# A graph layer on one core: the lower tiles of two symmetric matrices by transposing DMA in 16-bit planes instead of TensorE transposes

## The chip, the cores and the metric

The kernel runs on one core of one Trainium2 chip. The metric is the device time of one execution in microseconds (us). The core has five engines that run their own instruction streams and wait for each other through semaphores: TensorE (PE; its weight loads are PEld), VectorE (DVE), ScalarE (ACT), GpSimd (POOL) and SyncE (SP), which here issues every DMA. Sixteen DMA engines move what SP issues, in the order of one queue.

## What is computed

For each of 8 batches of 1024 tokens with 512 features:

```
h   = relu(layernorm(x))
z_l = h @ W_lang.T ;  z_g = h @ W_grav.T ;  v = h @ W_V.T
A_l = max(zn @ zn.T, 0),  zn = z_l / |z_l|         # zero on the diagonal
A_g = exp(-|z_g[n] - z_g[m]|**2 / (2 sigma**2))      # zero on the diagonal
K   = w * rownorm(A_l * adj) + (1-w) * rownorm(A_g * adj)
out = x + (K @ v) @ W_O.T
```

`adj` is a 1024 x 1024 mask of zeros and ones, the same for all batches, and not symmetric; `A_l` and `A_g` are symmetric before it is applied. `rownorm` divides a row by its sum.

## The kernel before

The 1024 tokens are T = 8 tiles of P = 128 rows. A product with f16 operands is done as three passes over high and low halves (`PASSES`), so each of the four 128-wide slices of the contraction takes three matmuls. W_V and W_O are multiplied into one matrix at the start.

**Symmetric matrices.** Of A_l (m = L) and A_g (m = G) only the diagonal tiles and the tiles above them are computed, with the `off` pieces: row i, from tile j, n tiles wide, 20 of them a batch. They lie in `tri` (f32, SBUF), row after row; `tri_at(m, i, j, n)` finds them. DVE finishes each piece from PSUM (`finish`), ACT applies the exponential to a row of G (`exp_row`). The tiles left of the diagonal in row i are the transposes of tiles (j, i) with j < i. Here PE makes them: `raws(m, i)` transposes i tiles of f32 into one of three PSUM banks `raw_bank`, 28 tiles for each of the two matrices, 56 a batch.

**A row of K.** `mask(b, i, m, last)` on DVE reads these transposes from PSUM (L747) and the rest of the row from `tri` (L752), multiplies with row i of `adjm`, writes the row to `masked(m, i)` and accumulates its sum; with m = G it also works out the two factors `wr` (L761). ACT scales row i of L by its factor (`scale_language`, L616), DVE adds G's row (`combine`, L766), ACT writes the high half (`high_row`, L612) and DVE the low half (`low_row`, L771). SP transposes both halves by DMA into `KT_of[i % 3]` (`transposes`, L399; each of 8 blocks of 128 columns). PE multiplies with v: `aggregate(i)`, 24 matmuls of 512 columns, into `kv_bank`, a single PSUM bank in all batches but the last. DVE adds x in `xr` (L876), and SP stores it (`store`, L361) and loads the next `xr` (`next_xr`, L350).

**The adjacency.** All 4 MB are loaded once into `adjm` (32 KB a partition, L380); POOL clears the eight diagonal tiles (L477).

**The order.** Every engine's stream is written out by hand. A batch begins with the diagonal products, the v products and the `off` pieces; the masks of rows 0 and 1 lie among these (`MASK_AT`). Then comes a loop over steps s = 0 to 8. In step s PE computes z products 2s and 2s + 1 of the next batch (12 matmuls of 512 columns each), between them the transposes of row s + 2, and then the product of row s - 1. DVE in step s does the low half of row s, the low halves of the two z products, the masks and the combination of row s + 2, and the output of row s - 1. ACT in step s does the high half of row s, the high halves of the z products and the scaling of row s + 2. SP in step s stores row s - 2, issues the two KT transposes of row s, and loads `xr` for a later row. The z, v, diagonal and `off` pieces take turns in four ring banks of PSUM. The last batch has no z products to do, runs its masks three rows ahead and has an order of its own. POOL does small steps of the layernorm of the next batch during the v and `off` parts and nothing after them.

## Time and profile before

| | us |
|---|---|
| median of 3 runs | 1312.25 (1312.0 to 1313.79) |
| the profiled execution | 1311.74 |
| its span in the trace | 1310.0 |
| PE busy | 1290.1 (98%) |
| DVE busy | 802.6 (61%) |
| ACT busy | 431.5 (33%) |
| POOL busy | 112.7 (9%) |
| DMA queue of SP | 34.9% of 16 engines |

The granted TensorE clock is full throughout. An engine's busy time says how much work it has. Whether that work is in the way is seen in what the other engines wait for and, in a timeline, in whether there is idle time between its instructions. Matmuls overlap in the records, so the price of one is read from the starts of its neighbours and not from its duration.

### The profile page before, as it was taken

How to read it: one execution, taken by the hardware profiler on the slowest of the kernel's cores; microseconds unless marked ns; L12 is line 12 of the kernel's file. 1: busy time of each engine (PE TensorE's matmuls, PEld its weight loads, DVE VectorE, ACT ScalarE, POOL GpSimd, SP SyncE). 2: the span in 40 equal slices, each digit the busy share in tenths (PEclk: the TensorE clock that was granted, in tenths of full speed). 3: DMA queues.
4: the chain of work that ended last, by engine and by line, in shares of the span. 5: the costliest groups of instructions: out<-in, count | busy, mean ns of one | idle time of the engine just before them, and what ended most of it. 6: DMA issues, size and time to landing. Idle time of an engine off the chain costs nothing.

```text
span 1310.0 us, 20256 instructions
## 1 busy us (share of the span) xinstructions
PE 1290.1 (98%) x7995; PEld 709.0 (54%) x7995; DVE 802.6 (61%) x2134; ACT 431.5 (33%) x703; POOL 112.7 (9%) x353
## 2 busy tenths in 40 slices
PE   7999999999999999999999999999999999999998
PEld 4465554655546555556556465564554655546554
DVE  5456774467735676366862677536775367743685
ACT  4344331343214332152331533215332253322231
POOL 4212000210002000030000300012000120000000
PEclk9999999999999999999999999999999999999999
DMA  8014154332444234341434404434043241440036
GB/s 335 3 35 95 33 97 105 90 65 46 105 91 114 33 65 97 100 110 17 88 88 115 97 17 81 97 97 97 17 102 91 82 98 33 97 97 33 17 65 161
DMA packets 225422, 108.28 MB, mean 83 GB/s; under 512 B 197680, under 2 KB 197680, under 8 KB 225328
## 3 DMA queue, kind: packets, MB, share of 16 engines
q1 hardware_dynamic: 225328, 106.99, 34.9%
q8 instruction: 63, 1.03, 0.3%
q14 instruction: 31, 0.25, 0.1%
HBM read 41.94 MB, written 16.78 MB: 45 GB/s over the span
## 4 chain that ended last, share of the span: by engine, by line
PE 84%; DVE 7%; ACT 4%; POOL 2%; issue 1%; DMA 1%; SPq 0%; DVEq 0%
PE bank L903 57%; PE bank L1047 23%; PE bank L890 3%; DVE v L648 1%; ACT KT L502 1%; DVE stats L662 1%; POOL ln L455 1%; DMA tri<-in_L_gnn_W_lang_dram 1%; DVE kn L654 1%; ACT v L497 1%; ACT mask_l L616 1%; DVE mask_g L781 1%; POOL ln L458 0%; ACT tri L557 0%; POOL ln L457 0%
## 5 line engine op out<-in xcount | busy, mean ns | idle before, releaser
L903 PE MATMUL bank<-zT 128*128 128x128 f16 (+3 forms) x3456 | 381.2, 272 | 0.0
L903 PE MATMUL bank<-hT,W 128*128 128x512 f16 x1536 | 349.1, 379 | 0.0
L903 PEld LDWEIGHTS bank<-zT 128*128 128x128 f16 x3456 | 258.5, 98 | 119.9
L1047 PE MATMUL bank<-v,KT 128*128 128x512 f16 x1152 | 256.1, 379 | 0.0
L903 PEld LDWEIGHTS bank<-hT,W 128*128 128x128 f16 x1536 | 150.0, 98 | 168.5 <-issue 0.6
L1047 PEld LDWEIGHTS bank<-v,KT 128*128 128x128 f16 x1152 | 112.7, 98 | 129.0 <-issue 0.3
L903 PE MATMUL bank<-W,hT 128*128 128x512 f16 x768 | 170.4, 379 | 3.8 <-ACT rows L576 3.8
L497 ACT ACTIVATE zT<-bank 128x512 f16<-128x512 f32 x128 | 75.2, 593 | 293.0 <-PE bank L903 293.0
L648 DVE TENSOR_TENSOR zT<-bank,zT 128x512 f16<-128x512 f32 x128 | 88.3, 690 | 123.1 <-ACT zT L497 123.0
L809 DVE SCALAR_TENSOR_TENSOR tri<-bank,col,rows 128x512 f32<-128x512 f32 (+3 forms) x160 | 93.6, 589 | 78.5 <-PE bank L903 77.4
L616 ACT ACTIVATE mask_l<-mask_l,wr 128x1024 f32<-128x1024 f32 x64 | 73.5, 1148 | 170.6 <-DVE wr L761 170.6
L903 PEld LDWEIGHTS bank<-W,hT 128*128 128x128 f16 x768 | 73.6, 98 | 88.6 <-ACT rows L576 5.0
L766 DVE SCALAR_TENSOR_TENSOR mask_l<-mask_g,wr,mask_l 128x1024 f32<-128x1024 f32 x64 | 82.2, 1284 | 52.1 <-ACT mask_l L616 51.4
L625 ACT ACTIVATE tri<-tri,beta 128x1024 f32<-128x1024 f32 (+3 forms) x64 | 49.6, 775 | 189.7 <-DVE tri L809 189.6
L876 DVE SCALAR_TENSOR_TENSOR xr<-bank,vun,xr 128x512 f32<-128x512 f32 x64 | 47.9, 749 | 93.3 <-PE bank L1047 85.0
L482 POOL TENSOR_TENSOR nrm<-sq,half_pos 128x8 f32<-128x8 f32 x8 | 13.2, 1645 | 942.2 <-DVE mask_l L781 942.2
L1047 PE MATMUL bank<-v,rows 128*128 128x512 f16 x384 | 85.5, 379 | 1.1 <-DVE xr L876 1.1
L890 PE MATMUL bank<-ident,tri 128*128 128x128 f32 x496 | 72.8, 277 | 8.4 <-DMA tri<-in_L_gnn_W_O_dram 6.3
L890 PEld LDWEIGHTS bank<-ident,tri 128*128 128x128 f32 x496 | 61.7, 143 | 28.2 <-issue 6.6
L648 DVE TENSOR_TENSOR v<-bank,v 128x512 f16<-128x512 f32 x64 | 44.2, 691 | 49.0 <-ACT v L497 48.7
L502 ACT ACTIVATE KT<-KT,ln 128x512 f32<-128x512 f32 x56 | 45.5, 812 | 52.1 <-POOL ln L460 51.5
L1047 PEld LDWEIGHTS bank<-v,rows 128*128 128x128 f16 x384 | 37.5, 98 | 44.9 <-DVE xr L876 1.6
(102 smaller groups left out, 905.7 us busy)
## 6 DMA issues: line engine op xcount, KB each, us to landing
xr<-in_x_dram SPq DMA_DIRECT2D x64, 256.0 KB, 2.9
out_dram<-xr SPq DMA_DIRECT2D x64, 256.0 KB, 2.2
KT<-in_x_dram SPq DMA_DIRECT2D x56, 256.0 KB, 3.2
adjm<-in_adj_dram SPq DMA_DIRECT2D x1, 4096.0 KB, 21.1
v<-in_x_dram SPq DMA_DIRECT2D x4, 512.0 KB, 12.1
tri<-in_L_gnn_W_O_dram SPq DMA_DIRECT2D x1, 1024.0 KB, 5.4
tri<-in_L_gnn_W_V_dram SPq DMA_DIRECT2D x1, 1024.0 KB, 8.4
tri<-in_L_gnn_W_lang_dram SPq DMA_DIRECT2D x1, 1024.0 KB, 11.3
```

Source lines behind the costliest of these rows:

```text
L482: nc.gpsimd.tensor_tensor(nrm[:, :], sq[:, L, :], half_pos[:, :], ALU.pow).then_inc(nrm_ready, 1)
L497: nc.scalar.activation(split_target(kind, k, HI), split_source(kind, where), ACT.Copy).then_inc(hi_ready[kind], 1)
L502: nc.scalar.activation(t, t, ACT.Relu, bias=ln[:, i, 3:4], scale=ln[:, i, 1:2]).then_inc(h_ready, 1)
L616: nc.scalar.activation(masked(L, i), masked(L, i), ACT.Copy, scale=wr[:, i % 2, L:L + 1]).then_inc(lscaled, 1)
L625: nc.scalar.activation(t, t, ACT.Exp, scale=beta[:, 0:1]).then_inc(exp_ready, 1)
L648: nc.vector.tensor_tensor(split_target(kind, k, LO), split_source(kind, where), split_target(kind, k, HI), ALU.subtract).then_inc(lo_ready ...
L766: nc.vector.scalar_tensor_tensor(masked(L, i), masked(G, i), wr[:, i % 2, G:G + 1], masked(L, i), ALU.mult, ALU.add).then_inc(k_ready, 1)
L809: return nc.vector.scalar_tensor_tensor(tri_at(m, i, j, n), src, col[:, m, i:i + 1], rows[:, m, j * P:(j + n) * P], op, op)
L876: nc.vector.scalar_tensor_tensor(xr[:, i % 2, :], product_bank(i, last)[:, :], vun[:, 0:1], xr[:, i % 2, :], ALU.mult, ALU.add).then_inc(o ...
L890: return nc.tensor.transpose(dst, src, ident[:, :])
L903: last = nc.tensor.matmul(dst, lhs(pl), rhs(pr), start=at == 0, stop=at == n - 1)
L1047: last = nc.tensor.matmul(product_bank(i, last_batch)[:, :], KT_of[i % KN][:, pl, j, :], v[:, pr, j, :], start=at == 0, stop=at == T * len ...
```

## The change

In all batches but the last the lower tiles no longer go through PE.

- `tri` is laid out so that the tiles (0..3, i) of a column have equal distance (`tile_at`). POOL copies column i above the diagonal into `plane[m]`, as two planes of 16 bits: the low words of the f32 numbers of i tiles, then the high words (`split_planes`). It is one instruction for i up to 4 and one more for each tile beyond.
- SP transposes the 2i blocks of 128 columns by DMA into `planeT[m]` (`transpose_planes`). There is one buffer for each of the two matrices.
- ACT writes the transposed planes back as words of `masked(m, i)` (`merge_planes`), which is then the f32 row left of the diagonal. In step s it merges row s + 3, ahead of the scaling of row s + 2.
- DVE masks this part in place, with one instruction for each matrix instead of one for each piece.
- `adjm` holds two rows (`AB = 2`) instead of eight. Each row of the adjacency is loaded again in each batch (`load_adj`), when the row two before it is masked (`wr_ready`), and POOL clears its diagonal tile before it makes the planes of the same row (`clear_diagonal`).
- The three PSUM banks that are free by this go to the row products, which use four in turn.

The last batch keeps PE's transposes and its two product banks.

The diff, cut to its core:

```diff
@@ -126,11 +131,13 @@
+    MERGE_AT = {6: (L, 1), 8: (G, 1), 14: (L, 2), 16: (G, 2)}
...
+    AB = 2
@@ -147,17 +154,20 @@
+        product_banks = {False: [kv_bank] + raw_bank[::-1], True: [kv_bank, raw_bank[2]]}
...
-        adjm = sb("adjm", [P, T, N])
+        adjm = sb("adjm", [P, AB, N])
...
-        tri = sb("tri", [P, 2, ROW_AT[T] * P])
+        tri = sb("tri", [P, 2, TILES * P])
+        plane = sb("plane", [P, 2, 2 * (T - 1) * P], U16)
+        planeT = sb("planeT", [P, 2, 2 * (T - 1) * P], U16)
@@ -254,6 +267,27 @@
+        def adj_turn(b, i):
+            return (b * T + i) % AB, (b * T + i) // AB + 1
+        def planes_of(buffer, m, i):
+            return buffer[:, m, 0:2 * i * P].rearrange("p (w j n) -> p w j n", w=2, j=i)
+        def halves(ap):
+            return ap.rearrange("p j (n w) -> p w j n", w=2)
+        def column(m, i):
+            t = tri[:, m, :].bitcast(U16).rearrange("p (t f) -> p t f", t=TILES)
+            n = min(i, T // 2)
+            groups = [(0, n, halves(t[:, i:i + T * (n - 1) + 1:T, :]))]
+            for j in range(T // 2, i):
+                groups.append((j, 1, halves(t[:, tile_at(j, i):tile_at(j, i) + 1, :])))
+            return groups
@@ -306,11 +340,11 @@
-            return raw_bank[2] if last and i % 2 == 1 else kv_bank
+            return product_banks[last][i % len(product_banks[last])]
...
-            at = (ROW_AT[i] + j - i) * P
+            at = tile_at(i, j) * P
@@ -377,7 +411,15 @@
-            sp.dma_start(adjm[:, :, :], adj.rearrange("(t p) m -> p t m", p=P)).then_inc(adj_loaded, 16)
+            def load_adj(b, i):
+                n, turn = adj_turn(b, i)
+                if turn > 1:
+                    sp.wait_ge(wr_ready, b * T + i - AB + 1)
+                sp.dma_start(adjm[:, n, :], adj[i % T * P:(i % T + 1) * P, :]).then_inc(adj_loaded[n], 16)
+            for i in range(AB):
+                load_adj(0, i)
@@ -407,15 +449,40 @@
+                def transpose_planes(m, i):
+                    if i > 1:
+                        sp.wait_ge(merged[m], nth(T - 1, b, i - 2))
+                    sp.wait_ge(planes_ready[m], nth(T - 1, b, i - 1))
+                    sp.sem_inc(plane_begun, 1)
+                    sp.dma_start_transpose(planeT[:, m, 0:2 * i * P].rearrange("p (c n) -> p c n", n=P),
+                                           plane[:, m, 0:2 * i * P]).then_inc(plane_landed[m], 16)
+                for i in range(AB, 2 * AB):
+                    if not last:
+                        for m in (L, G):
+                            transpose_planes(m, i - 1)
+                    load_adj(b, i)
+                if not last:
+                    for m in (L, G):
+                        transpose_planes(m, 3)
...
+                    if last:
+                        for i in {2: (4, 5), 3: (6,), 4: (7,)}.get(s, ()):
+                            load_adj(b, i)
...
+                    if not last and s + 2 * AB < T + AB:
+                        load_adj(b, s + 2 * AB)
+                    if not last and s + 4 < T:
+                        for m in (L, G):
+                            transpose_planes(m, s + 4)
@@ -471,11 +538,28 @@
-            pool.wait_ge(adj_loaded, 16)
-            for i in range(T):
-                d = adjm[:, i, i * P:(i + 1) * P]
+            def clear_diagonal(b, i):
+                n, turn = adj_turn(b, i)
+                pool.wait_ge(adj_loaded[n], 16 * turn)
+                d = adjm[:, n, i % T * P:(i % T + 1) * P]
...
-                                        pattern=[[-1, P]], channel_multiplier=1).then_inc(adj_ready, 1)
+                                        pattern=[[-1, P]], channel_multiplier=1).then_inc(adj_ready[n], 1)
+            for i in range(AB):
+                clear_diagonal(0, i)
+            def split_planes(b, m, i):
+                if i > 1:
+                    pool.wait_ge(plane_landed[m], 16 * nth(T - 1, b, i - 2))
+                if m == L:
+                    pool.wait_ge(off_done, nth(OFF, b, off_piece(L, i - 1, i)))
+                else:
+                    pool.wait_ge(exp_ready, nth(T, b, i - 1))
+                for j, n, words in column(m, i):
+                    ins = nc.gpsimd.tensor_copy(planes_of(plane, m, i)[:, :, j:j + n, :], words)
+                ins.then_inc(planes_ready[m], 1)
@@ -484,6 +568,11 @@
+                for i in range(AB, T if last else T + AB):
+                    if not last and i <= T:
+                        for m in (L, G):
+                            split_planes(b, m, i - 1)
+                    clear_diagonal(b, i)
@@ -580,6 +669,8 @@
+                    if kind == "off" and k in MERGE_AT and not last:
+                        merge_planes(b, *MERGE_AT[k])
@@ -598,6 +689,9 @@
+                    if s + 3 < T and not last:
+                        for m in (L, G):
+                            merge_planes(b, m, s + 3)
@@ -610,6 +704,16 @@
+            def merge_planes(b, m, i):
+                act.wait_ge(plane_landed[m], 16 * nth(T - 1, b, i - 1))
+                if m == L and i > 2:
+                    act.wait_ge(k_split, nth(T, b, i - 3))
+                if m == G and i > 1:
+                    act.wait_ge(k_ready, nth(T, b, i - 2))
+                nc.scalar.activation(halves(masked(m, i)[:, 0:i * P].bitcast(U16).rearrange("p (j f) -> p j f", j=i)),
+                                     planes_of(planeT, m, i), ACT.Copy).then_inc(merged[m], 1)
@@ -739,18 +841,26 @@
+                turn = adj_turn(b, i)
+                if m == L:
+                    dve.wait_ge(adj_ready[turn[0]], turn[1])
+                row = adjm[:, turn[0], :]
...
+                if i > 0 and not last:
+                    dve.wait_ge(merged[m], nth(T - 1, b, i - 1))
+                    nc.vector.scalar_tensor_tensor(masked(m, i)[:, 0:i * P], masked(m, i)[:, 0:i * P], scalar,
+                                                   row[:, 0:i * P], op, ALU.mult, accum_out=part[:, i, m, 0:1])
...
-                    if (pm, pi) == (m, i):
-                        dve.wait_ge(raw_full, nth(RAW, b, piece))
+                    if (pm, pi) == (m, i) and last:
+                        dve.wait_ge(raw_full, piece + 1)
...
-                                                       adjm[:, i, j * P:(j + n) * P], op, ALU.mult,
+                                                       row[:, j * P:(j + n) * P], op, ALU.mult,
...
-                                                     adjm[:, i, i * P:N], op, ALU.mult, accum_out=part[:, i, m, 2:3])
+                                                     row[:, i * P:N], op, ALU.mult, accum_out=part[:, i, m, 2:3])
@@ -982,7 +1092,7 @@
-                                pe.wait_ge(raw_masked, nth(RAW, b, before))
+                                pe.wait_ge(raw_masked, before + 1)
@@ -1021,7 +1131,7 @@
-                        if k == RAW1_AT:
+                        if k == RAW1_AT and last_batch:
@@ -1035,7 +1145,7 @@
-                    turns = 2 if last_batch else 1
+                    turns = len(product_banks[last_batch])
@@ -1056,11 +1166,11 @@
-                        if s + ahead < T:
+                        if s + ahead < T and last_batch:
...
-                    if s + ahead < T:
+                    if s + ahead < T and last_batch:
```

PE, in the loop of a batch, before (`hT,W` is a z product, `ident,tri` transposes, `v,KT` a row product):

```order
L903 MATMUL bank<-hT,W 128x512 x12
L890 MATMUL bank<-ident,tri 128x128 x2
L903 MATMUL bank<-hT,W 128x512 x12
L890 MATMUL bank<-ident,tri 128x128 x3
L903 MATMUL bank<-hT,W 128x512 x12
L890 MATMUL bank<-ident,tri 128x128 x3
L1047 MATMUL bank<-v,KT 128x512 x24
L903 MATMUL bank<-hT,W 128x512 x12
```

The same place after the change:

```order
L1013 MATMUL bank<-hT,W 128x512 x48
L1157 MATMUL bank<-v,KT 128x512 x24
L1013 MATMUL bank<-hT,W 128x512 x24
L1157 MATMUL bank<-v,KT 128x512 x24
L1013 MATMUL bank<-hT,W 128x512 x24
```

The transposes between the z products are gone; z products and row products follow each other directly.

SP, before, from the KT transposes of row 1 to those of row 3 (each line of a pair is the high or the low half):

```order
L399 DMA_TRANSPOSE KT<-rows 128x8x128 [waits k_hi]
L399 DMA_TRANSPOSE KT<-rows 128x8x128 [waits k_split]
L361 DMA out_dram<-xr 128x512 [waits out_ready]
L399 DMA_TRANSPOSE rows<-kn 128x8x128 [waits k_hi]
L399 DMA_TRANSPOSE rows<-kn 128x8x128 [waits k_split]
L350 DMA xr<-in_x_dram 128x512 [waits stored0]
L361 DMA out_dram<-xr 128x512 [waits out_ready]
L399 DMA_TRANSPOSE KT<-rows 128x8x128 [waits k_hi]
L399 DMA_TRANSPOSE KT<-rows 128x8x128 [waits k_split]
```

And after the change, from the KT transposes of row 1 to the plane transposes of row 6:

```order
L441 DMA_TRANSPOSE KT<-rows 128x8x128 [waits k_hi]
L441 DMA_TRANSPOSE KT<-rows 128x8x128 [waits k_split]
L419 DMA adjm<-in_adj_dram 128x1024 [waits wr_ready]
L458 DMA_TRANSPOSE planeT<-plane 128x10x128 [waits merged0,planes_ready0]
L458 DMA_TRANSPOSE planeT<-plane 128x10x128 [waits merged1,planes_ready1]
L395 DMA out_dram<-xr 128x512 [waits out_ready]
L441 DMA_TRANSPOSE rows<-kn 128x8x128 [waits k_hi]
L441 DMA_TRANSPOSE rows<-kn 128x8x128 [waits k_split]
L384 DMA xr<-in_x_dram 128x512 [waits stored0]
L419 DMA adjm<-in_adj_dram 128x1024 [waits wr_ready]
L458 DMA_TRANSPOSE planeT<-plane 128x12x128 [waits merged0,planes_ready0]
L458 DMA_TRANSPOSE planeT<-plane 128x12x128 [waits merged1,planes_ready1]
```

Between the KT pairs of rows 1 and 2 now stand the load of adjacency row 5 and the transposes of row 5's planes, with waits for POOL (`planes_ready`) and ACT (`merged`).

ACT, before, in two steps of the loop:

```order
L497 ACTIVATE zT<-bank 128x512 [waits z_full] x2
L616 ACTIVATE mask_l<-mask_l,wr 128x1024 [waits wr_ready]
L612 ACTIVATE rows<-mask_l 128x1024 [waits k_ready]
L497 ACTIVATE zT<-bank 128x512 [waits z_full] x2
L616 ACTIVATE mask_l<-mask_l,wr 128x1024 [waits wr_ready]
```

And after the change:

```order
L586 ACTIVATE zT<-bank 128x512 [waits z_full] x2
L715 ACTIVATE mask_l<-planeT 128x2x384 [waits k_split,plane_landed0]
L715 ACTIVATE mask_g<-planeT 128x2x384 [waits k_ready,plane_landed1]
L720 ACTIVATE mask_l<-mask_l,wr 128x1024 [waits wr_ready]
L706 ACTIVATE rows<-mask_l 128x1024 [waits k_ready]
L586 ACTIVATE zT<-bank 128x512 [waits z_full] x2
L715 ACTIVATE mask_l<-planeT 128x2x512 [waits k_split,plane_landed0]
L715 ACTIVATE mask_g<-planeT 128x2x512 [waits k_ready,plane_landed1]
L720 ACTIVATE mask_l<-mask_l,wr 128x1024 [waits wr_ready]
```

Two merges of the next row but one's planes stand ahead of each scaling, and wait for the landing of both.

## Rows read from the trace of the kernel before

**Rows 1.** The page's busy table: busy us, share of the span, instructions.
```profile
PE 1290.1 (98%) x7995; PEld 709.0 (54%) x7995; DVE 802.6 (61%) x2134; ACT 431.5 (33%) x703; POOL 112.7 (9%) x353
```

**Rows 2.** Waits of PE: engine, line, awaited: us in total, times, longest.
```profile
PE bank L903 <- ACT rows L576: 3.8, 7, 0.5
...
PE bank L1047 <- DVE xr L876: 1.1, 1, 1.1
```

**Rows 3.** Timeline of PE over one batch: start, duration, engine, line, operation, count.
```profile
551.43 10.88 PE L903 MATMUL bank<-zT 128*128 128x128 f16 x192
...
621.19 2.75 PE L903 MATMUL bank<-hT,W 128*128 128x512 f16 x12
623.78 0.38 PE L890 MATMUL bank<-ident,tri 128*128 128x128 f32 x2
624.00 2.75 PE L903 MATMUL bank<-hT,W 128*128 128x512 f16 x12
...
674.76 0.93 PE L890 MATMUL bank<-ident,tri 128*128 128x128 f32 x7
675.53 2.75 PE L903 MATMUL bank<-hT,W 128*128 128x512 f16 x12
...
709.96 10.21 PE L903 MATMUL bank<-zT 128*128 128x128 f16 x180
```

**Rows 4.** The page's costliest groups: count, busy us, mean ns, idle time before.
```profile
L616 ACT ACTIVATE mask_l<-mask_l,wr 128x1024 f32<-128x1024 f32 x64 | 73.5, 1148 | 170.6 <-DVE wr L761 170.6
...
L890 PE MATMUL bank<-ident,tri 128*128 128x128 f32 x496 | 72.8, 277 | 8.4 <-DMA tri<-in_L_gnn_W_O_dram 6.3
```

**Rows 5.** Timeline, all engines, of step 0 of the same batch.
```profile
630.55 0.16 DVE L761 TENSOR_TENSOR wr<-deg,wk 128x2 f32<-128x2 f32 x1
630.74 1.15 ACT L616 ACTIVATE mask_l<-mask_l,wr 128x1024 f32<-128x1024 f32 x1 [3.36 <-DVE wr L761]
...
631.92 1.28 DVE L766 SCALAR_TENSOR_TENSOR mask_l<-mask_g,wr,mask_l 128x1024 f32<-128x1024 f32 x1 [1.22 <-ACT mask_l L616]
```

**Rows 6.** Timeline of SP's queue in the same batch: issue times of DMAs.
```profile
622.22 2.62 SPq L399 DMA_TRANSPOSE KT<-kn  x2
...
641.97 0.35 SPq L361 DMA_DIRECT2D out_dram<-xr  x1
...
645.14 0.57 SPq L350 DMA_DIRECT2D xr<-in_x_dram  x1
```

**Rows 7.** DMA view: count, KB each, median us from issue to landing.
```profile
xr<-in_x_dram SPq DMA_DIRECT2D x64, 256.0 KB, 2.9
...
adjm<-in_adj_dram SPq DMA_DIRECT2D x1, 4096.0 KB, 21.1
...
KT<-kn SPq DMA_TRANSPOSE x48, 3.2
```

**Rows 8.** Windows: busy time of each engine, granted clock, DMA share, GB/s.
```profile
10.00:15.00 5.00, 4.52 (x11) 2.16 (x12) 2.87 (x7) 1.15 (x3) 2.48 (x10) 1.00 1.05 390
623.00:626.10 3.10, 3.10 (x17) 1.53 (x16) 3.06 (x8) 1.39 (x3) 0.00 (x0) 1.00 0.87 168
```

**Rows 9.** Groups of POOL by form: count, busy us, mean ns, idle before.
```profile
L471 POOL TENSOR_SCALAR_AFFINE_SELECT spread<-spread 128x2048 bf16<-128x2048 bf16 x3 | 6.0, 2006 | 0.8 <-POOL spread L471 0.5 <-POOL spread L468 0.2
L477 POOL TENSOR_SCALAR_AFFINE_SELECT adjm<-adjm 128x128 f32<-128x128 f32 x8 | 2.0, 293 | 0.0
```

**Rows 10.** Timeline, all engines, where POOL and DVE overlap, at two places.
```profile
29.77 1.80 POOL L468 MEMSET spread<- 128x2048 bf16 x1
30.46 1.19 DVE L687 COPY wide<-wmax 128x128 f32<-128x128 f32 x1
...
573.95 0.68 DVE L654 TENSOR_TENSOR kn<-KT,kn 128x512 f16<-128x512 f32 x1
574.03 0.64 POOL L458 TENSOR_TENSOR ln<-ln,h_scale_neg 128x1 f32<-128x1 f32 x1
```

More of the change, by code:

```diff
@@ L31 @@
 I32 = mybir.dt.int32
+U16 = mybir.dt.uint16
 ALU = mybir.AluOpType
@@ L55, in gnn_kernel, with tile_at @@
     ZT = 2 * KC * HALF
-    ROW_AT = [sum(T - r for r in range(i)) for i in range(T + 1)]
+    TILES = T * (T + 1) // 2
+    def tile_at(i, j):
+        return T * i + j if i < T // 2 else T * T - (T + 1) * i + j
     off_pieces = []
@@ L215, in gnn_kernel @@
         w_loaded = [sem(f"w_loaded{i}") for i in range(4)]
-        adj_loaded, gs_loaded = sem("adj_loaded"), sem("gs_loaded")
+        adj_loaded, adj_ready = [sem(f"adj_loaded{i}") for i in range(AB)], [sem(f"adj_ready{i}") for i in range(AB)]
+        gs_loaded = sem("gs_loaded")
         spread_step = sem("spread_step")
-        consts_ready, ident_ready, adj_ready = sem("consts_ready"), sem("ident_ready"), sem("adj_ready")
+        consts_ready, ident_ready = sem("consts_ready"), sem("ident_ready")
         wmax_ready, wide_ready, mx_full = sem("wmax_ready"), sem("wide_ready"), sem("mx_full")
@@ L237, in gnn_kernel @@
         corner_done, exp_ready = sem("corner_done"), sem("exp_ready")
+        planes_ready, plane_landed = [sem(f"planes_ready{m}") for m in (L, G)], [sem(f"plane_landed{m}") for m in (L, G)]
+        plane_begun, merged = sem("plane_begun"), [sem(f"merged{m}") for m in (L, G)]
         raw_full, raw_masked = sem("raw_full"), sem("raw_masked")
@@ L732, in _ @@
             link(nc.vector.tensor_scalar_mul(vun[:, :], wun[:, 2:3], 1.0 / K_SCALE))
-            dve.wait_ge(adj_ready, T)
             link(nc.vector.memset(part[:, :, :, :], 0.0))
```

## The prediction

> **What bounds the kernel now.** Read the page's busy table first: TensorE (PE) is busy 1290.1 of 1310.0 us, VectorE (DVE) 802.6 [rows 1]. The view of waits then shows that PE's waits for other engines inside the batches are small: 3.8 us for copied rows, 1.1 us for the product bank [rows 2]. PE's timeline of one batch gives 158.5 us from one batch's first diagonal product (551.43) to the next one's (709.96), with nothing empty in the loop [rows 3]. So PE's own work sets the time; taking work from it pays only while everyone else still delivers within PE's new pace.
>
> **What leaves PE.** In seven of eight batches 56 transposes go, 392 in all. The group view says 277 ns each [rows 4], but matmuls overlap: two of them move the next product by 624.00 - 623.78 = 0.22 us, seven by 675.53 - 674.76 = 0.77 us [rows 3], so one costs 0.11 us. 56 x 0.11 = 6.2 us a batch, 43 us over seven. The four product banks free at most the 1.1 us wait [rows 2]; I count nothing.
> The Trainium skill (TensorE: Matmul & The Clock Gate, Part 4: PE-mode transpose) gives about 275 ns for a transpose within a kernel. The group's mean agrees as a duration; taken as the price it would give 392 x 0.275 = 108 us. The start-to-start rows contradict that, so it gets no chance of its own.
>
> **What the loop allows.** Without the transposes a step of the loop is two z products (623.78 - 621.19 = 2.59 us each [rows 3]) and one row product, twice as long: 10.36 us. Count from the start of z product 0. The product of row 4 then starts after twelve z and four row products: 12 x 2.59 + 4 x 5.18 = 51.8 us. KT of row 4 must have landed by then.
>
> **What replaces them, and in which queue.** SP is one queue in order, and it now holds, between the KT transposes of row s and those of row s+1: the load of adjacency row s+4, and the plane transposes of row s+4, which wait for POOL's parts. POOL makes those parts only after it has cleared the diagonal of that same adjacency row, so after the load has landed. That makes a serial loop: load, clear, split L, transpose planes L and G, store, KT transposes, xr load, next load. Behind a waiting SP stand the KT transposes, and PE waits for these. The terms for one turn with row i (i = 4 to 7):
> - Load of 512 KB: 256 KB land in 2.9 us [rows 7], 256 KB more at 390 GB/s [rows 8] are 0.7: 3.6 us. Ends: 2.9 and, queued behind the KT transposes' 0.87 x 3.1 = 2.7 us of all DMA engines [rows 8], 6.3.
> - Clear: 0.3 us [rows 9].
> - Split L, 256 x i elements of 16 bits. No row shows a 16-bit strided copy on POOL. The nearest, a one-input select, takes 293 ns for 128 elements and 2006 for 2048 [rows 9]: 0.89 ns an element and 0.18 us an instruction. With one instruction up to i = 4, then 2, 3, 4: 1.1, 1.5, 1.9, 2.3 us. Ends: half (elements of half the bytes) and double. G's split hides behind SP's issue of L.
> - Issue of two plane transposes of 2i blocks: two KT transposes of 8 blocks take 2.62 us [rows 6], 0.16 a block: 2.6, 3.2, 3.9, 4.6 us. Lower end: 2.6 whatever the size.
> - KT pair 2.6; store 0.35 from i = 5; xr load 0.57 before the loads of i = 6, 7 [rows 6], with 0.6 of DMA queue behind it.
> Turns: 10.2, 11.5, 13.8, 14.9 = 50.4 us. The first load waits for wr of row 2, which ends at 630.55 + 0.16, 9.5 us after z product 0 began [rows 3, 5]; the last KT lands 3.2 - 1.3 = 1.9 us after its issue ends [rows 6, 7]. Sum 61.8: PE waits 10.0 us a batch, against 6.2 saved: +3.8, times seven +27 us.
>
> **The shared port.** A POOL multiply that takes 0.19 us took 0.64 when a DVE subtraction with two SBUF inputs began just before it (573.95 for 0.68; it ended with it) [rows 10]. In the loop DVE's masks, combine and low part, all with two SBUF inputs, hold about 4.8 of 10.4 us (four of 1.2 us; the combine is 1.28 [rows 5]), 46%. POOL has 1 + 2(i - 3) instructions a turn, 24 over the four; each waits on average 0.46 x half of a 0.9 us operation = 0.2 us: 4.8 us a batch, 34 us over seven. Ends: nothing, and 0.9 each. I take 0.2.
> The Trainium skill (SBUF — State Buffer, Who interferes with whom) says that a DVE instruction with two SBUF inputs and a POOL instruction that reads SBUF exclude each other, whichever starts second waiting. The trace agrees for POOL's side (0.64).
>
> **What costs nothing, and why.** ScalarE gets 14 merges a batch, 14336 elements; at 1148 ns for 1024 [rows 4] that is 16 us of its 150, most beside PE. But they stand ahead of the scale: the merges of row s+3 must end before row s+2 is scaled, then combined (at once after the scale, 630.74 to 631.92 [rows 5]). For row 7: G's planes land about with KT of row 4; merge 2.0, scale 1.15, combine 1.3, out 0.7, low part 1.2, KT issue and landing 4.5 make 10.9 us, against the 10.36 of a step: no more than 0.5 us late, so row 4's stall is the batch's, and later rows have no planes. DVE's mask sources change from PSUM to SBUF at the same element counts: nothing. Streaming adds 4 MB a batch, in the turns above. At the start 1 MB instead of 4 is loaded behind the weights; the long load landed in 21.1 us [rows 7], before its first reader: nothing. The last batch keeps PE's transposes; its row 7 is loaded one DVE step ahead of its mask: nothing, with 2 us of cover.
>
> **Forecast.** 1311.74 (the profiled run; the median is 1312.25, the same) - 43 + 70 + 34 = 1373 us. The 70 is seven times 10.0.
>
> **Rivals.**
> A. The loop keeps pace: the faster side. With the low ends the turns are 2.9 + 0.3 + (0.55, 0.75, 0.95, 1.15) + 2.6 + 2.6, and stores and xr loads 2.2 in all: 39.2. With 9.5 and 1.9 that is 50.6, under 51.8: no wait, 1311.7 - 43 = 1269. It decides from 4 turns of 10.1 us on average. For it: each low end alone is possible, and PE is full today. Against: it needs all at once; the plane transposes alone move 24 blocks a turn at i = 6, and eight already take 1.35 us of all 16 engines [rows 8]. Partly true, it gives 1269 to 1309.
> B. DVE is held too, or POOL's copy is slower. A DVE copy that overlapped a POOL memset took 1.19 us [rows 10]; so DVE, 24 times behind splits of up to 1.1 us, loses another 4.8 us a batch where SP then waits for wr: 1407. By the skill's rule of exclusion just named the same would follow. With POOL at twice the time an element, both splits outlast SP's issue: 2 x split - issue adds 1.5, 1.8, 2.0, 2.2 = 7.5 us a batch, 52 us: 1425.
> C. Gain and waits cancel: 1312. A wait of 6.2 us a batch; a narrow band of the terms.
> That the change doesn't take the transposes from PE is excluded by the order of instructions.
>
> **Chances.** Forecast, 1335 to 1390: 0.43. B, above: 0.30. A: 0.18. C: 0.04. Waits a little over the gain, 1315 to 1335: 0.05. So faster 0.18, same 0.04, slower 0.78, where 0.2% is about what a measurement can tell from no change. The range 1290 to 1430 leaves out the full form of A (0.11) and the tail of B (0.08).
>
> **What would show it.** PE's timeline with idle time ahead of the products of rows 1 to 4, released by SP's KT transposes, about 10 to 15 us a batch, and none ahead of rows 5 to 7. SP: adjacency load to first plane transpose of i = 7 about 6.5 us. POOL's copies of 1024 elements near 1.1 us, some longer. ScalarE idle ahead of the merges, released by the planes' landing. The transposes' 43 us gone whatever else. It is wrong if SP reaches the KT transposes within 10 us a turn, if POOL's copy runs at half the rate I took, or if PE's longest wait lies elsewhere.

## The result, and the profile after

The changed kernel takes 1398.97 us (median of four runs, 1396.93 to 1399.86) against 1312.12 before (1311.98 to 1313.79): 1.065 times the time before, 95% interval 1.0638 to 1.0663. The forecast was 1373 us, slower, with a range up to 1430. The profiled execution has a span of 1396.5 us.

The page of the changed kernel, to be held against [rows 1]. The last row is the granted clock of TensorE in 40 slices, which was 9 throughout before.

```profile
span 1396.5 us, 20019 instructions
...
PE 1296.0 (93%) x7603; PEld 672.3 (48%) x7603; DVE 839.6 (60%) x2050; ACT 548.7 (39%) x801; POOL 292.2 (21%) x591
...
PEclk9999989999899998999989999899998999999999
```

PE has 392 instructions fewer, and yet its busy time has not fallen (1290.1 before). The clock falls below 9 in six of the slices, about once in every batch with planes. That is where the busy time comes from: in the kernel with POOL's split first (below), whose clock stays at 9, the same 7603 matmuls are busy for 1248.2 us. The waits of PE inside the batches are these (they answer to [rows 2]; the columns are the engine and line, what was awaited, us in total, times, longest):

```profile
PE bank L1157 <- DMA KT<-kn: 30.8, 8, 4.6
PE bank L1157 <- DMA KT<-rows: 25.7, 14, 3.9
PE bank L1157 <- DMA rows<-kn: 24.5, 7, 3.9
```

All three lines are one thing: the row product (L1157) waits for the transposed row KT, whose buffers lie partly in `KT` and partly in `rows`. Together they are 81.0 us, 11.6 for each of the seven batches with planes. PE's timeline of one batch shows where (it answers to [rows 3]):

```profile
589.58 10.88 PE L1013 MATMUL bank<-zT 128*128 128x128 f16 x192
...
659.12 10.52 PE L1013 MATMUL bank<-hT,W 128*128 128x512 f16 x48
669.48 5.34 PE L1157 MATMUL bank<-v,KT 128*128 128x512 f16 x24
...
680.76 5.35 PE L1157 MATMUL bank<-v,KT 128*128 128x512 f16 x24 [0.76 <-DMA KT<-rows]
...
695.22 8.19 PE L1157 MATMUL bank<-v,rows 128*128 128x512 f16 x24 [3.93 <-DMA rows<-kn]
...
710.65 7.04 PE L1157 MATMUL bank<-v,KT 128*128 128x512 f16 x24 [2.06 <-DMA KT<-rows]
...
727.42 7.45 PE L1157 MATMUL bank<-v,KT 128*128 128x512 f16 x24 [4.55 <-DMA KT<-kn]
...
739.89 5.34 PE L1157 MATMUL bank<-v,rows 128*128 128x512 f16 x24
...
760.61 9.60 PE L1013 MATMUL bank<-zT 128*128 128x128 f16 x169
```

The batch takes 760.61 - 589.58 = 171.0 us, 12.5 more than the 158.5 before. The batches are not quite alike: from the first one's diagonal products (78.20) to the seventh one's (1101.88) they take 170.6 on average, 12.1 more than before, and seven times that is 85 us, nearly the whole loss of 87. The rest lies ahead of the first batch, which began at 75.83 before and at 78.20 here; that start lies near 76 or near 78 in the profiles of the other kernels too (76.18 with POOL's split first, 78.27 with the adjacency resident), so it isn't due to the change. Products of rows 1 to 4 wait, those of rows 5 to 7 don't. The products of rows 2, 3 and 4 are also longer than 5.34 us. The windows around row 2's product say why (columns as in [rows 8]):

```profile
691.00:695.00 4.00, 0.30 (x2) 0.00 (x0) 0.82 (x1) 3.60 (x5) 0.00 (x0) 0.90 0.93 189
695.00:701.00 6.00, 5.78 (x14) 2.09 (x15) 6.00 (x12) 1.05 (x3) 3.22 (x4) 0.50 0.36 122
701.00:709.00 8.00, 7.59 (x35) 3.22 (x33) 1.91 (x6) 3.50 (x2) 2.32 (x4) 1.00 0.83 170
```

PE was empty for 3.9 us, at the end of which the clock fell, and then worked for about 6 us at a granted clock of 0.50, which is the 1.2 GHz level. The Trainium skill (TensorE: Matmul & The Clock Gate, Part 1: The HAM clock gate) names these two levels and says that an idle TensorE falls to the lower one; this trace agrees.

SP's queue in the same batch (it answers to [rows 6]): the turn of row 4, and that of row 7.

```profile
668.67 0.33 SPq L419 DMA_DIRECT2D adjm<-in_adj_dram  x1
673.50 2.61 SPq L458 DMA_TRANSPOSE planeT<-plane  x2
676.22 2.65 SPq L441 DMA_TRANSPOSE KT<-rows  x2
678.92 0.57 SPq L419 DMA_DIRECT2D adjm<-in_adj_dram  x1
...
709.44 0.44 SPq L419 DMA_DIRECT2D adjm<-in_adj_dram  x1
716.79 4.51 SPq L458 DMA_TRANSPOSE planeT<-plane  x2
721.35 1.10 SPq L395 DMA_DIRECT2D out_dram<-xr  x1
722.56 2.72 SPq L441 DMA_TRANSPOSE KT<-kn  x2
```

From the issue of a load to that of its planes SP gets nothing else out, for 4.8 us in the first turn and 7.35 in the last. From the load at 668.67 to the end of the KT pair of row 4 at 725.28 are 56.6 us, four turns where PE's pace allows 10.4 each. The waits of SP's queue name whom it awaits in that time (us in total, times, longest):

```profile
SPq L457 <- POOL plane L561: 264.5, 69, 7.6
```

### The profile page after: what moved, and what is told of

It is laid out like the page before. It is cut to its first block, busy times and chain, and to the rows that moved or that the text cites. A ratio compares the mean times of both kernels' runs of the same rounds, so it can differ in the third digit from the quotient of the medians.

```text
span 1396.5 us, 20019 instructions
## 1 busy us (share of the span) xinstructions
PE 1296.0 (93%) x7603; PEld 672.3 (48%) x7603; DVE 839.6 (60%) x2050; ACT 548.7 (39%) x801; POOL 292.2 (21%) x591
## 4 chain that ended last, share of the span: by engine, by line
PE 39%; issue 34%; POOL 13%; DVE 6%; ACT 4%; DMA 2%; SPq 2%; POOLq 0%; DVEq 0%
PE bank L1013 24%; PE bank L1157 13%; POOL plane L561 10%; DMA KT<-kn 2%; DVE v L752 1%; ACT KT L591 1%; DVE stats L766 1%; PE bank L1059 1%; POOL ln L522 1%; SPq L458 1%; PE bank L1000 1%; SPq L441 1%; ACT v L586 1%; DVE kn L758 1%; ACT tri L729 1%
## 5 line engine op out<-in xcount | busy, mean ns | idle before, releaser
L1013 PE MATMUL bank<-hT,W 128*128 128x512 f16 x1536 | 341.1, 379 | 0.0
L1157 PE MATMUL bank<-v,KT 128*128 128x512 f16 x1152 | 282.5, 406 | 56.6 <-DMA KT<-kn 30.8
L1157 PEld LDWEIGHTS bank<-v,KT 128*128 128x128 f16 x1152 | 117.4, 103 | 216.9 <-issue 68.9
L546 POOL TENSOR_SCALAR_AFFINE_SELECT adjm<-adjm 128x128 f32<-128x128 f32 x64 | 32.7, 511 | 649.1 <-DMA adjm<-in_adj_dram 649.1
L561 POOL COPY plane<-tri 128x256 uint16<-128x256 uint16 (+3 forms) x182 | 150.8, 866 | 41.8 <-ACT tri L729 38.9
L715 ACT ACTIVATE mask_l<-planeT 128x256 uint16<-128x256 uint16 (+6 forms) x49 | 66.0, 1347 | 203.7 <-DMA planeT<-plane 203.7
L586 ACT ACTIVATE zT<-bank 128x512 f16<-128x512 f32 x128 | 71.5, 585 | 148.1 <-PE bank L1013 147.8
L1157 PE MATMUL bank<-v,rows 128*128 128x512 f16 x384 | 101.0, 428 | 25.1 <-DMA rows<-kn 24.5
L1157 PEld LDWEIGHTS bank<-v,rows 128*128 128x128 f16 x384 | 40.8, 108 | 83.8 <-DMA rows<-kn 28.0
L715 ACT ACTIVATE mask_g<-planeT 128x256 uint16<-128x256 uint16 (+6 forms) x49 | 65.5, 1338 | 15.1 <-DMA planeT<-plane 14.7
```

Of the source, the lines that this page charges most:

```text
L546: nc.gpsimd.affine_select(out=d, in_=d, compare_op=ALU.not_equal, fill=0.0, base=0, pattern=[[-1, P]], channel_multiplier=1).then_inc(adj_ ...
L561: ins = nc.gpsimd.tensor_copy(planes_of(plane, m, i)[:, :, j:j + n, :], words)
L586: nc.scalar.activation(split_target(kind, k, HI), split_source(kind, where), ACT.Copy).then_inc(hi_ready[kind], 1)
L715: nc.scalar.activation(halves(masked(m, i)[:, 0:i * P].bitcast(U16).rearrange("p (j f) -> p j f", j=i)), planes_of(planeT, m, i), ACT.Copy ...
L1013: last = nc.tensor.matmul(dst, lhs(pl), rhs(pr), start=at == 0, stop=at == n - 1)
L1157: last = nc.tensor.matmul(product_bank(i, last_batch)[:, :], KT_of[i % KN][:, pl, j, :], v[:, pr, j, :], start=at == 0, stop=at == T * len ...
```

## The experiments

Twelve kernels were run. The kernel before, run beside each group on the same chip, had medians of 1312.1 to 1314.0 us.

**Split ahead of clear.** The last row read above makes POOL's split the suspect, and POOL splits row i only after it has cleared the diagonal of adjacency row i. The two have nothing to do with each other; only their order on POOL ties them.

```
-                for i in range(AB, T if last else T + AB):
-                    if not last and i <= T:
-                        for m in (L, G):
-                            split_planes(b, m, i - 1)
-                    clear_diagonal(b, i)
+                if not last:
+                    for m in (L, G):
+                        split_planes(b, m, 1)
+                for i in range(AB, T if last else T + AB):
+                    if not last and i < T:
+                        for m in (L, G):
+                            split_planes(b, m, i)
+                    clear_diagonal(b, i)
```

> POOL splits row i into planes before it clears the diagonal of adjacency row i, instead of after; nothing else differs from the changed kernel. Theory (the serial loop on SP): the load and the clear leave the loop (3.8 + 0.5 us a turn), and the split of row i runs while SP issues the KT transposes, so a turn of the four falls from 14.1 us on average below the 10.4 of PE's step. PE waits at most 2 us a batch: 1270 to 1290 us. Rival 1 (ScalarE's merges ahead of the scale set the wait): their place is unchanged, so 1380 or more. Rival 2 (what costs the time is DVE held by POOL's copies at the shared port): the same 24 copies of the same size, so 1350 to 1399.

Measured: 1272.12 us, 0.9684 of before (0.9671 to 0.9697), inside the expected range. Both rivals fall. POOL makes as many copies (L561) at nearly the same durations as in the changed kernel, and ScalarE's merges stand in the same place. VectorE, too, is busy for as long (837.0 us against 839.6), so what POOL's copies cost it isn't what the changed kernel loses. SP's queue of this kernel, rows 4 and 5:

```profile
615.05 0.33 SPq L419 DMA_DIRECT2D adjm<-in_adj_dram  x1
615.50 3.17 SPq L458 DMA_TRANSPOSE planeT<-plane  x2
618.78 2.62 SPq L441 DMA_TRANSPOSE KT<-rows  x2
624.06 0.33 SPq L419 DMA_DIRECT2D adjm<-in_adj_dram  x1
624.52 4.05 SPq L458 DMA_TRANSPOSE planeT<-plane  x2
```

The planes go out 0.45 us after the load is issued, not 4.8, and SP's wait for POOL falls from 264.5 us to this:

```profile
SPq L457 <- POOL plane L561: 14.3, 7, 2.2
```

**The load two rows earlier.** The same knot, cut at another place: four row buffers, POOL's order left as it was.

```
-    AB = 2
+    AB = 4
...
-                    if not last and s + 2 * AB < T + AB:
-                        load_adj(b, s + 2 * AB)
+                    if not last and s + 6 < T + AB:
+                        load_adj(b, s + 6)
```

> From the changed kernel: four row buffers for the streamed adjacency instead of two, and each load issued two rows earlier (that of row s+6 in step s). POOL still clears row i before it splits row i, SP still has the planes ahead of KT. Theory (the serial loop needs the load in it): the row has long landed when POOL comes to it, so POOL splits as soon as the planes before have landed, and PE waits at most 2 us a batch: 1270 to 1290 us. Rival (what is slow is POOL's clear and split themselves, or SP's planes ahead of KT, and the load is beside the point): 1340 or more.

Measured: 1272.16 us (0.9676 to 0.9711 of before). With the load out of the loop, POOL's order doesn't matter.

**No load and no clear in the batches.** The adjacency stays in SBUF as 16-bit numbers, loaded once over POOL's own queue.

```
-        adjm = sb("adjm", [P, AB, N])
+        adjm = sb("adjm", [P, T, N], BF16)
...
+            nc.gpsimd.dma_start(adjm[:, :, :], adj.rearrange("(t p) m -> p t m", p=P)).then_inc(adj_loaded[0], 16)
```

> The whole adjacency is kept in SBUF for all batches, as bf16 (its values are 0 and 1), loaded and cleared once in the head; no load and no clear in the batches. Planes, splits, merges and product banks as in the changed kernel. Theory (serial loop): turns of split, planes and KT only, about 10 us at most, and the split can start as soon as the planes before have landed: 1265 to 1285 us. Rival 1 (merges ahead of the scale): 1380 or more. Rival 2 (port): 1350 to 1399. Rival 3 (the bytes of the streaming contend with the transposes at the DMA engines): this falls here as the theory says, but the run with streaming alone tells it apart.

Measured: 1270.08 us, 0.9671 of before (0.9658 to 0.9685), the fastest kernel here, though by 2 us only. The edit also changes the type of the adjacency, so these 2 us have no single cause. Two batches' first diagonal products, from PE's timeline:

```profile
535.69 10.88 PE L1007 MATMUL bank<-zT 128*128 128x128 f16 x192
...
688.12 10.88 PE L1007 MATMUL bank<-zT 128*128 128x128 f16 x192
```

A batch takes 152.4 us, 6.1 less than before.

**Streaming alone, in the kernel before.**

```
-        adjm = sb("adjm", [P, T, N])
+        adjm = sb("adjm", [P, AB, N])
...
+                    if not last and s + 2 * AB < T + AB:
+                        load_adj(b, s + 2 * AB)
```

> The kernel before (PE transposes, one product bank) with nothing but the adjacency streamed through two row buffers in every batch, loaded and cleared where the changed kernel does it. Theory: SP isn't held by anything, the loads land before their masks: 1312 us, within 3. Rival 3 (the 4 MB a batch contend with the transposes and xr loads at the DMA engines, or the clears hold DVE): 1325 or more.

Measured: 1313.86 us against 1313.96, ratio 1.000 (0.9992 to 1.0009). The streaming costs nothing by itself; it becomes dear as a link in the loop. This kernel has PE's transposes and the resident one doesn't, and neither waits for KT: (1313.9 - 1270.1) / 392 = 0.11 us for a transpose.

**Short splits.** What POOL's time in the loop is worth:

```
-                    ins = nc.gpsimd.tensor_copy(planes_of(plane, m, i)[:, :, j:j + n, :], words)
+                    ins = nc.gpsimd.tensor_copy(planes_of(plane, m, i)[:, :, j, 0:16], zeros[:, :, :])
```

> Each of POOL's copies moves only 2x16 zeros per partition, whatever the row: as many instructions, in the same places and with the same waits, next to no time on POOL. The planes hold no data, so the lower tiles of A are left out of the computation. The loads, the clears, the plane transposes at full size and the merges stay. Theory: the splits' 11.6 us (6.8 undisturbed and 4.8 of port) leave the four turns, 56.5 becomes 45: KT of row 4 lands at 9.6 + 45 + 2.1 = 56.7 after z product 0 against 51.8, PE waits 5 us and saves 6.2 in a batch: 1300 to 1320 us. Rival 1 (merges): 1380 or more. Rival 2 (DVE held at the port costs beyond SP's loop): below 1290.

Measured: 1346.33 us, 53 less than the changed kernel, but 26 above the upper end of what I expected. Product 4 begins 60.6 us after z product 0, not 56.7. The four turns lost 7.5 us, not 11.6: I had taken out the waits at the port with the bytes, but a short copy waits too, once for each instruction. POOL's timeline of this kernel, row 7:

```profile
682.98 0.29 POOL L549 TENSOR_SCALAR_AFFINE_SELECT adjm<-adjm 128x128 f32<-128x128 f32 x1 [10.42 <-DMA adjm<-in_adj_dram]
683.22 2.97 POOL L564 COPY plane<-zeros 128x32 uint16<-128x32 uint16 x8
```

Eight copies of 32 elements take 2.97 us, 0.37 each, where the shortest of the 182 took 0.20. And the granted clock fell in this kernel too: product 4 took 7.84 us. With 60.6 - 51.8 = 8.8 of wait, 2.5 for the slow product and 6.2 saved, seven batches give 1312 + 36 = 1348, against 1346 measured.

**One copy a split.** As many bytes in fewer instructions:

```
-                for j, n, words in column(m, i):
-                    ins = nc.gpsimd.tensor_copy(planes_of(plane, m, i)[:, :, j:j + n, :], words)
+                t = tri[:, m, :].bitcast(U16).rearrange("p (t f) -> p t f", t=TILES)
+                nc.gpsimd.tensor_copy(planes_of(plane, m, i), halves(t[:, 1:1 + i, :]))
```

> From the changed kernel: each split of POOL is one instruction of the same size (2 x i x 128 elements of 16 bits) that reads i tiles of A's first row instead of the tiles of column i, which take 1 to 4 instructions. The planes so hold the wrong tiles; all else stays. In the four turns there are 1 + 2 = 3 instructions on POOL instead of 3, 5, 7 and 9. Theory (POOL waits for the shared port once for each instruction, 0.2 to 0.35 us): L's splits lose 6 instructions with 0.12 us of their own each and a wait of 0.2 to 0.35: 2 to 3 us a batch, 1378 to 1385 us. Rival (the port holds POOL in proportion to the bytes): the own 0.7 us alone, 1394 us.

Measured: 1368.71 us, 30 less than the changed kernel, more than the theory's 14 to 21 (and far from the rival's 5). In the traces, the four stretches from load to planes fall from 26.8 to 23.7 us, by about the 2 to 3 us expected. Beside that, those from planes to the end of KT fall from 28.4 to 27.1: G's split had outlasted SP's issue of L's planes, which I had taken as hidden. The port's other side is in the groups by form of VectorE, first of this kernel, then of the one with short splits:

```profile
L861 DVE SCALAR_TENSOR_TENSOR mask_l<-tri,adjm 128x256 f32<-128x256 f32 x8 | 13.6, 1703 | 0.0
```

```profile
L865 DVE SCALAR_TENSOR_TENSOR mask_l<-tri,adjm 128x256 f32<-128x256 f32 x8 | 3.4, 431 | 0.0
```

A mask of 256 elements takes 1.70 us beside long copies, and 0.43 beside very short ones. So VectorE is held too, as the Trainium skill says (SBUF — State Buffer, Who interferes with whom: whichever of the two starts second is blocked). Yet this kernel is faster than the changed one: this holding isn't on its longest path.

**KT ahead of the planes.**

```
+                    if not last and 0 < s and s + 3 < T:
+                        for m in (L, G):
+                            transpose_planes(m, s + 3)
                     if not last and s + 2 * AB < T + AB:
                         load_adj(b, s + 2 * AB)
-                    if not last and s + 4 < T:
-                        for m in (L, G):
-                            transpose_planes(m, s + 4)
```

> From the changed kernel: SP issues the plane transposes of row s+3 in step s, behind the KT transposes and the xr load and ahead of the adjacency load of row s+4, where the changed kernel issues those of row s+4 behind that load. So KT of row s+1 is no longer queued behind planes that wait for the load, the clear and the split. Theory: the loop over load, clear and split is cut, but the planes of row s+3 now start only after KT of row s, and ScalarE merges them (2.1 to 4.4 us for both) ahead of the scale of row s+2 and of the high part of row s+1: for row 7 issue 4.6, landing 2, G's merge 2.2, scale 1.1, high part 1.0, with KT 2.7 and xr 0.6 ahead make 14 us against PE's 10.4. So less time than the changed kernel, still more than before: 1345 to 1375 us. Rival (SP's queue order alone is the cause): 1270 to 1290. Rival (order on SP does not matter, the port does): 1390 or more.

Measured: 1371.11 us (1.043 to 1.0465 of before), as expected. The loop is cut, and another has taken its place. ScalarE's timeline, step 4 of a batch (the idle time in front of the merge is in brackets):

```profile
708.24 2.21 ACT L715 ACTIVATE mask_l<-planeT 128x1792 uint16<-128x1792 uint16 x1 [9.83 <-DMA planeT<-plane]
710.32 2.19 ACT L715 ACTIVATE mask_g<-planeT 128x1792 uint16<-128x1792 uint16 x1
712.37 1.13 ACT L720 ACTIVATE mask_l<-mask_l,wr 128x1024 f32<-128x1024 f32 x1
713.39 1.05 ACT L706 ACTIVATE rows<-mask_l 128x1024 f16<-128x1024 f32 x1
```

Merge, merge, scale, then the high part of row 5 that the next KT transposes need.

**The scale ahead of the merges**, alone and with KT ahead of the planes.

```
+                    if s + ahead < T:
+                        scale_language(b, s + ahead)
                     if s + 3 < T and not last:
                         for m in (L, G):
                             merge_planes(b, m, s + 3)
-                    if s + ahead < T:
-                        scale_language(b, s + ahead)
```

> From the changed kernel: ScalarE scales row s+2 before it merges the planes of row s+3, not after. Theory (serial loop on SP): ScalarE's merges are not what PE's longest waits hang on, so nothing is gained: 1385 to 1405 us. Rival 1 (merges ahead of the scale set the wait): 3 to 4 us less for each of four steps, 1310 or less.

> From the changed kernel: both of two earlier edits, the planes of row s+3 issued behind the KT transposes of row s (alone 1371 us), and ScalarE's scale of row s+2 ahead of the merges of row s+3 (alone 1395 us, next to nothing). Theory: with the planes behind KT, what PE waits for is ScalarE, whose scale and high part stand behind both merges; with the scale taken out from behind them the combine is early, though the high part of the next row still follows the merges: 1315 to 1345 us, much more than the two edits' gains of 28 and 4 us together. Rival (KT's place in SP's queue and the port are all there is to it): 1365 to 1371.

Measured: 1394.65 us alone, 4 less than the changed kernel and at the edge of what these runs tell apart, and 1323.46 us with both edits. So ScalarE's order isn't what the changed kernel waits for, and it is most of what the kernel with KT first waits for: there it is worth 48 us, not 4. The kernel with both edits is still 51 us above the one with the split first; what holds those 51 us was not taken apart.

**Filler.** Is the fall of the clock due to PE being empty, and what does it cost?

```
+                    if not last_batch:
+                        for _ in range({2: 17, 3: 9, 4: 19}.get(i, 0)):
+                            nc.tensor.matmul(product_bank(i, last_batch)[:, :], W[2][:, HI, 0, 0:P], W[2][:, HI, 0, :],
+                                             start=True, stop=True)
                     pe.wait_ge(kt_ready[i % KN], kt_landed(b, i))
```

> From the changed kernel: ahead of its wait for KT, TensorE runs 17, 9 and 19 matmuls of 512 columns into the product bank in the products of rows 2, 3 and 4 of seven batches (0.216 us each, 3.7, 1.9 and 4.1 us, inside the idle 4.1, 2.1 and 4.6 us); the product's first matmul overwrites them. They keep PE busy where it would be empty. Theory: the granted clock stays at 1.0 through the loop, so the three slow products (8.19, 7.04 and 7.45 us against 5.34) all take 5.34. Only the last of them adds to the batch, since the two others end inside what the next KT dictates: 2.1 us a batch, 1384 us, within 5. Rival (the slow products also hold up the stores, which stand ahead of the KT transposes on SP): all 6.7 us a batch, 1352. Rival (the fall of the clock is not tied to PE being empty): 1399.

Measured: 1387.10 us, 12 less than the changed kernel, near the 15 of the theory and far from the rivals' 0 and 47. PE's timeline of this kernel, products of rows 2 to 4 with the filler (L1155) ahead of each:

```profile
684.58 3.83 PE L1155 MATMUL bank<-W 128*128 128x512 f16 x17
688.25 5.34 PE L1161 MATMUL bank<-v,rows 128*128 128x512 f16 x24
...
698.61 2.11 PE L1155 MATMUL bank<-W 128*128 128x512 f16 x9
703.58 7.04 PE L1161 MATMUL bank<-v,KT 128*128 128x512 f16 x24 [2.86 <-DMA KT<-rows]
...
715.63 4.26 PE L1155 MATMUL bank<-W 128*128 128x512 f16 x19
720.46 5.35 PE L1161 MATMUL bank<-v,KT 128*128 128x512 f16 x24 [0.56 <-DMA KT<-kn]
```

Where the filler covered the wait, the product took 5.34 us; where nine matmuls left 2.9 us empty, it took 7.04. Only the last slow product adds to the batch: the end of the others is overtaken by the next wait for KT. Otherwise the kernel would have gained far more than 12 us.

**One product bank**, in the kernel with the split first, and in the changed kernel.

```
-        product_banks = {False: [kv_bank] + raw_bank[::-1], True: [kv_bank, raw_bank[2]]}
+        product_banks = {False: [kv_bank], True: [kv_bank, raw_bank[2]]}
```

> From the kernel with the split ahead of the clear (1272 us): the row products of the first seven batches all go to one PSUM bank again, as before the change, so TensorE waits for VectorE's read of product i-1 before product i. Theory (the four banks are worth nothing): 1272 us, within 2; at most 1.1 us of waiting, as in the kernel before. Rival (with the transposes gone a product follows the last read sooner, and the four banks are part of the gain): 1277 or more.

> From the changed kernel: the row products of the first seven batches go to one PSUM bank, all else as changed (POOL clears, then splits). The same edit cost 14.5 us (1286.6 against 1272.1) where the split stands ahead of the clear. Theory: VectorE reads product i-1 right after the combine of row i+2, which waits for merges of planes that SP issued a turn before it issues KT of row i; with the serial loop in place that read is done long before KT of row i has landed, so the bank's wait is hidden behind the wait for KT: 1399 us, within 4. Rival (the bank's wait adds to the others here too): 1410 or more.

Measured: 1286.58 us against 1272.12 (14.5 more), and 1411.44 us against 1398.97 (12.5 more). I expected nothing, twice; the rivals' 1277 or more and 1410 or more came true. PE's waits in the second kernel name the bank alone, and no longer KT:

```profile
PE bank L1157 <- DVE xr L986: 99.6, 29, 5.6
```

VectorE reads product i-1 only behind the combine of row i+2, whose scale stands behind both merges of row i+3. My expectation for the second run had an error in it: those planes stand in SP's queue directly ahead of KT of row i, not a turn before. So two chains start from the same planes and end nearly together. In the changed kernel product 4 began at 727.42, when KT had landed, and VectorE read product 3 at about the same time:

```profile
728.26 0.75 DVE L986 SCALAR_TENSOR_TENSOR xr<-bank,vun,xr 128x512 f32<-128x512 f32 x1
```

With one bank the one over ScalarE and VectorE is the longer.

## Why the prediction was right

It was right in sign, in mechanism and in place, and its range held the time. It was 26 us short, and would have been further off if some of its errors hadn't cancelled: that part is luck.

- **What leaves PE: right.** 0.11 us a transpose, 6.2 us a batch. The kernels without waits for KT show it: 152.4 us a batch against 158.5. The figure of 275 ns a transpose would have made 108 us of it.
- **The serial loop: right.** PE's waits stand before rows 1 to 4, released by KT, none before rows 5 to 7, as forecast. Taking the load out of it, or the split from behind the load, removes all of the loss and leaves the gain. By the prediction's terms, product 4 begins 61.8 + 4.8 = 66.6 us after z product 0; it began 727.42 - 659.12 = 68.3 after it. The first load came after 9.55 us (forecast 9.5), the last landing took 2.1 (1.9), and the four turns 56.6 (50.4 and the port's 4.8).
- **Inside the turns, errors that nearly cancel.** Load, clear and L's split with the port took 26.8 us; 22.4 were forecast without the port. The planes were forecast at 14.3 and took 14.1, but for another reason: the issue alone was 12.6 in the kernel with short splits (2.6 to 3.7 a turn), and G's split, costed at nothing, outlasted it by 1.5. Stores took 0.90 to 1.21 us of SP each, up to the start of the next issue, where [rows 6] gave 0.35: 2 us more over three turns. The row of before was right for before; a store right behind plane transposes takes longer to issue (0.79 to 1.10 us in this batch). Why it does wasn't tried.
- **The shared port: right for POOL.** In this batch's loop the 20 copies take 17.0 us, where 1.03 for 1024 and 0.39 for 256 elements (the shortest seen) would make 13.0; the four clears take 2.5 for 1.2. That is 5.3 us; 4.8 were forecast. But the forecast counted all 24 instructions, also G's ten copies, which it had called hidden behind SP's issue. From the clears' starts to the planes SP waited 11.45 us against 8.0 undisturbed, so 3.5 stood in SP's way there; only with the 1.5 by which G's split outlasted the issue does it come near 4.8.
- **The step that failed: what PE does after it has waited.** The prediction ended each wait at the landing of KT, and took the product that follows at 5.18 us of pace. It took up to 8.19 at a clock of 0.50. The one that isn't overtaken, row 4's, adds 7.45 - 5.34 = 2.1 us a batch, 15 us in all; the filler gave back 12 of it. With the 1.7 us of the loop above, 3.8 x 7 = 27: 1373 + 27 = 1400, against 1399. So near a hit has luck in it as well, since this batch is 0.4 us longer than the average.
- **ScalarE's merges: right in the changed kernel, and nearer to the edge than written.** Putting the scale ahead of them gained 4 us at most. They took 2.21 us for row 7 (2.0 forecast). But "ahead of the scale" is the next loop behind the first: 48 us of it show once KT stands ahead of the planes.
- **The four banks: the term of nothing hid a cost.** I sized them by the 1.1 us that the kernel before waits for its bank. The same change moves the read of that bank behind the merges; without the four banks it would have cost 12.5 us more. The sum is right because the change brought the banks along, and not for the reason given.
- **Streaming at nothing: right**, 1313.9 against 1314.0. With the seven batches' 85 us and the later start of the first, nothing is left over for the last batch either.
- **Rival B** (VectorE held too): the holding is real (a mask of 768 elements takes 1.68 us on average in the changed kernel, 0.97 in the one with short splits), but in the four turns SP waits for `wr` only before the first load, and that came on time. What the holding costs the changed kernel in all wasn't tried alone; the kernel with the split first has it too and loses nothing. POOL's copy at twice the time didn't occur. The rival's 7.5 us a batch for that case doesn't follow from its own rule: doubled splits of 2.2, 3.0, 3.8 and 4.6 us, taken twice, less the issues of 2.6 to 4.6, make 12.9. **Rival A**, 1269 us, is about the time that three kernels reach (1270 to 1272), but by taking a link from the loop, not by faster terms.

## What to carry to other kernels

When a transfer, a helper's work and the next transfer stand in one in-order queue, add up the turn around that queue, and ask of each link whether the data needs it or only the order of two lines does: here two lines of POOL were worth 127 us. Moving one link can expose the next loop behind it, as KT ahead of the planes did, so price edits in pairs. A wait of TensorE can cost more than its length: what followed it here often ran at half the clock.

## What was not expected of the hardware

- After 3.9 us empty, TensorE's granted clock was 0.50 for about 6 us, and a product of 24 matmuls took 8.19 us instead of 5.34; after 2.9 us empty (behind nine filler matmuls) 7.04. The length of the gap doesn't decide it alone: 2.06 us in front of row 3's product in the changed kernel were followed by 7.04, and 3.66 us in front of one product of the kernel with short splits (at 1185.98) by 5.34.
- A copy of 32 elements on POOL took 0.20 us at the shortest and 0.33 on average; a strided 16-bit copy of 1024 elements 1.03 at the shortest and 1.29 on average. A VectorE mask of 256 elements beside POOL's long copies took four times its time (1.70 us for 0.43).
- Issuing two transposes of 8 blocks took SP 2.6 us, two of 14 blocks 3.7 (in the kernel with short splits): 0.09 us for each block more, not in proportion.
- A store of 256 KB took SP 0.34 us to issue, and 0.79 to 1.10 right behind plane transposes.
